# Transposes of tiles 0 to 3 of each norm issued behind the last output product of the stage before

**Trace summary.** The page is one execution under the profiler, slowest core; times in us unless marked ns, Lnnn a source line. Parts: engine busy times, 40 slices in busy tenths (PEclk is TensorE's granted clock), DMA queues, the critical chain, the costliest instruction groups (busy, mean ns, idle before and its releaser), DMA issues. The chain is left out here.

```text
span 1690.1 us, 22766 instructions
## 1 busy us (share of the span) xinstructions
PE 1588.4 (94%) x8504; PEld 1276.1 (76%) x8504; DVE 987.8 (58%) x1948; ACT 660.3 (39%) x1193; POOL 202.4 (12%) x146
## 2 busy tenths in 40 slices
PE   8688699999999999999889999999999999989998
PEld 6565487787788778876777788788878877767876
DVE  5996777766765776677433442552553346246755
ACT  4475434433343443333333332332332323426541
POOL 8321040000000000000340000000000000703330
PEclk9899999999999999999999999999999999999999
DMA  6010011101110110100111110110110100202231
GB/s 231 29 45 30 5 59 51 61 15 39 38 50 1 63 50 13 38 13 26 45 52 38 38 51 1 61 50 12 50 54 21 38 13 25 77 10 73 77 92 50
DMA packets 26023, 75.44 MB, mean 45 GB/s; under 512 B 3888, under 2 KB 4624, under 8 KB 25680
## 3 DMA queue, kind: packets, MB, share of 16 engines
q1 hardware_dynamic: 25552, 73.16, 13.0%
q0 software_dynamic: 384, 1.05, 0.2%
HBM read 72.10 MB, written 2.10 MB: 44 GB/s over the span
## 5 line engine op out<-in xcount | busy, mean ns | idle before, releaser
L83 PE MATMUL bankY<-sb_Bwo,sb_BoT 128*128 128x512 f32 x768 | 194.4, 403 | 0.3 <-DVE sb_BoT L1077 0.3
L83 PE MATMUL bankY<-sb_Dwo,sb_DoT 128*128 128x512 f32 x768 | 192.3, 399 | 0.3 <-DVE sb_DoT L1077 0.3
L83 PE MATMUL bankA<-sb_xT,sb_Bwq 128*128 128x512 f32 x768 | 190.7, 397 | 1.1 <-issue 1.1
L83 PE MATMUL bankA<-sb_xT,sb_Dwq 128*128 128x512 f32 x768 | 189.9, 396 | 0.0
L83 PEld LDWEIGHTS bankY<-sb_Bwo,sb_BoT 128*128 128x128 f32 x768 | 141.6, 190 | 42.5 <-issue 13.2
L83 PEld LDWEIGHTS bankY<-sb_Dwo,sb_DoT 128*128 128x128 f32 x768 | 139.8, 188 | 41.7 <-issue 13.3
L83 PEld LDWEIGHTS bankA<-sb_xT,sb_Bwq 128*128 128x128 f32 x768 | 142.3, 188 | 35.7 <-issue 4.4
L83 PEld LDWEIGHTS bankA<-sb_xT,sb_Dwq 128*128 128x128 f32 x768 | 142.2, 188 | 33.9 <-issue 2.7
L1008 DVE TENSOR_TENSOR sb_BqT<-bankA,sb_Btable 128x512 f32<-128x512 f32 x64 | 44.2, 691 | 151.2 <-ACT sb_Bsw L905 151.2
L1044 DVE TENSOR_TENSOR sb_xtok<-sb_xtok,bankY 128x512 f32<-128x512 f32 x128 | 87.1, 681 | 53.7 <-PE bankY L83 53.6
L905 ACT ACTIVATE sb_Bsw<-bankA 64x512 f32<-64x512 f32 x160 | 94.7, 592 | 54.9 <-PE bankA L83 51.7
(11 more groups left out here) (273 smaller groups left out, 2985.8 us busy)
## 6 DMA issues: line engine op xcount, KB each, us to landing
sb_raw<-in_w_attn SPq DMA_DIRECT2D x80, 512.0 KB, 3.5
sb_raw<-in_q_gu SPq DMA_DIRECT2D x22, 256.0 KB, 2.7
sb_raw<-in_q_d SPq DMA_DIRECT2D x11, 256.0 KB, 2.6
sb_raw<-in_wqk SPq DMA_DIRECT2D x8, 256.0 KB, 2.6
sb_rawx<-in_xT SPq DMA_DIRECT2D x4, 512.0 KB, 5.9
sb_raw<-in_ctxT SPq DMA_DIRECT2D x4, 512.0 KB, 6.2
sb_xtok<-in_x_tok SPq DMA_DIRECT2D x1, 2048.0 KB, 12.9
sb_raw<-in_ctx_tok SPq DMA_DIRECT2D x4, 512.0 KB, 3.7
```

What stands on the lines that cost most here:

```text
L83: last = nc.tensor.matmul(out, lhs, rhs, start=start and i == 0, stop=stop and i == len(pairs) - 1)
```

**Starting point.**

- time, median of 3: 1686.52 us (1686.01 to 1686.56)
- profiled execution, own time / span: 1692.06 / 1690.1 us
- mean granted TensorE clock: 0.979
- TensorE matmul / weight load busy: 1588.4 us (94%) / 1276.1 us (76%)
- VectorE / ScalarE / GpSimd busy: 987.8 (58%) / 660.3 (39%) / 202.4 us (12%)

**Task.**

```python
x = _layernorm(x + _L0_attn_ref(x, w_attn, b_attn, w_proj, b_proj))        # A: 32 heads of 16
x = _layernorm(x + _L0_xattn_ref(x, ctx, ctx, pos, mask, Wq, Wk, Wv, Wo))  # B: 32 query, 8 key heads of 128, rope
x = _layernorm(x + _L0_ffn_ref(x, base_W, router_W, lora_A, lora_B))       # C: dense product and top-2 of 8 experts
x = _layernorm(x + _L1_attn_ref(x, wq, wk, wv, wo))                        # D: as B, from x alone, window of 64
x = _layernorm(x + _L1_xattn_ref(x, ctx, Wq, bq, Wk, bk))                  # E: one head of 512
x = _layernorm(x + _L1_ffn_ref(x, gate, up, down))                         # F: gated, 1376 wide, low-rank terms
```

**Patch.** The transposes of tiles 0 to 3 stand at the end of TensorE's program of the stage before, behind its last product; those of tiles 4 to 7 stay at the head. The eight tiles go to six banks (`bankA` is taken in), tiles 6 and 7 into the banks of tiles 0 and 1. First products that write `bankA` wait until the low parts of tiles 0 to 3 are done. The high and low parts stay at the head of the stage. The norm after stage F is not transposed.

```diff
--- before.py
+++ after.py
@@ -102,7 +102,8 @@
     rstd = sb(ctx, "ln_rstd", [P, NT]); offset = sb(ctx, "ln_offset", [P, NT])
     epsilon = sb(ctx, "ln_epsilon", [P, 1])
     LN_GROUPS = [(0, 4), (4, 6), (6, 8)]
-    ln_banks = [bankT[0], bankT[1], bankY[0], bankY[1]]
+    ln_banks = [bankT[0], bankT[1], bankA[0], bankA[1], bankY[0], bankY[1], bankT[0], bankT[1]]
+    EARLY = range(4)
 
     def ln_roots(act, n, g):
         first, end = LN_GROUPS[g]
@@ -146,25 +147,25 @@
             dve.wait_ge(ln_offset, (n + 1) * len(LN_GROUPS))
             nc.vector.tensor_scalar(xtok[:, t, :], xtok[:, t, :], rstd[:, t:t + 1], offset[:, t:t + 1], ALU.mult, ALU.add).then_inc(ln_last, 1)
 
-    def ln_low_parts(dve, n):
-        for t in range(NT):
+    def ln_low_parts(dve, n, tiles=range(NT)):
+        for t in tiles:
             dve.wait_ge(ln_high, n * NT + t + 1)
-            nc.vector.tensor_tensor(xT[1][:, :, t * P:(t + 1) * P], ln_banks[t % 4][:].rearrange("p (k c) -> p k c", k=KC),
+            nc.vector.tensor_tensor(xT[1][:, :, t * P:(t + 1) * P], ln_banks[t][:].rearrange("p (k c) -> p k c", k=KC),
                                     f32(xT[0][:, :, t * P:(t + 1) * P]), ALU.subtract).then_inc(ln_low, 1)
 
-    def ln_high_parts(act, n):
-        for t in range(NT):
+    def ln_high_parts(act, n, tiles=range(NT)):
+        for t in tiles:
             act.wait_ge(ln_tr, n * NT + t + 1)
             nc.scalar.activation(xT[0][:, :, t * P:(t + 1) * P],
-                                 ln_banks[t % 4][:].rearrange("p (k c) -> p k c", k=KC), ACT.Copy).then_inc(ln_high, 1)
-
-    def ln_tensor(pe, n):
-        for t in range(NT):
+                                 ln_banks[t][:].rearrange("p (k c) -> p k c", k=KC), ACT.Copy).then_inc(ln_high, 1)
+
+    def ln_tensor(pe, n, tiles=range(4, NT)):
+        for t in tiles:
             wait_normalised(pe, n, t)
-            if t >= 4:
-                pe.wait_ge(ln_low, n * NT + t - 3)
+            if t >= 6:
+                pe.wait_ge(ln_low, n * NT + t - 5)
             for k in range(KC):
-                done = nc.tensor.transpose(ln_banks[t % 4][:, k * P:(k + 1) * P], xtok[:, t, k * P:(k + 1) * P], ident[:])
+                done = nc.tensor.transpose(ln_banks[t][:, k * P:(k + 1) * P], xtok[:, t, k * P:(k + 1) * P], ident[:])
             done.then_inc(ln_tr, 1)
 
 
@@ -436,6 +437,7 @@
                             output_last(n - LAST_CHUNK - 1)
                     attend(n)
                 output_last(NT - 1)
+                ln_tensor(pe, 0, EARLY)
 
             @block.scalar
             def _(act):
@@ -792,7 +794,7 @@
                     def project(part, x):
                         bank, (kind, n) = take(part, x), x
                         if part.order is START and not (rope and kind in "KV"):
-                            tiles = {"V": 2 * n + 2, "K": NT // 2 * (n % 2 + 1), "Q": NT // 2 * (n // 4 + 1), "S": NT // 2}[kind]
+                            tiles = {"V": max(2 * n + 2, 4), "K": NT // 2 * (n % 2 + 1), "Q": NT // 2 * (n // 4 + 1), "S": NT // 2}[kind]
                             pe.wait_ge(ln_low, norm * NT + tiles)
                         if kind == "K":
                             if part.order is START and n == 0:
@@ -841,6 +843,8 @@
                         if rope:
                             pe.wait_ge(gathered, 16 * NT)
                         for x in START:
+                            if rope and x == ("V", 0):
+                                pe.wait_ge(ln_low, norm * NT + 4)
                             if rope and x[0] == "V":
                                 flip(2 * x[1], 2 * x[1] + 1)
                             project(part, x)
@@ -873,6 +877,7 @@
                             if u % NT == NT - 1:
                                 output(part, u)
                     run(pe, start, turn)
+                    ln_tensor(pe, norm + 1, EARLY)
 
                 def projected(u, final):
 
@@ -1143,7 +1148,7 @@
                 ln_tensor(pe, 1)
                 pe.wait_ge(w_low, 1)
                 for t in range(NT):
-                    pe.wait_ge(ln_low, NT + t + 1)
+                    pe.wait_ge(ln_low, NT + max(t + 1, 4))
                     if t >= 2:
                         pe.wait_ge(a_done, 2 * (t - 1))
                     product(bankA[t % 2][:, 0:256], [x for k in range(KC) for x in three([s[:, k, tok(t)] for s in xT], [w[:, k, :] for w in war])]).then_inc(a_ready, 1)
@@ -1175,6 +1180,7 @@
                     experts(t - 2)
                 experts(NT - 2)
                 experts(NT - 1)
+                ln_tensor(pe, 2, EARLY)
 
             @block.scalar
             def _(act):
@@ -1282,6 +1288,8 @@
                         a, m, h = PIECES[n]
                         if h == 0 and m % 2 == 0:
                             pe.wait_ge(w_low, 2 * (1 - a) + m // 2 + 1)
+                        if n < 2:
+                            pe.wait_ge(ln_low, 3 * NT + 3 + n)
                         if a == 0:
                             pe.wait_ge(ln_low, 3 * NT + NT // 2 * (h + 1))
                         if n >= 2:
@@ -1324,6 +1332,7 @@
                 scores(1)
                 flip(1)
                 attend(4, 5, 6, 7)
+                ln_tensor(pe, 4, EARLY)
 
             @block.scalar
             def _(act):
```

**Estimate beforehand.** The prediction took TensorE's first product at each of five stage heads to bound the kernel: 6.1 us from B to E plus 2.4 us in F, 8.5 us, less 1.3 us for the clock, gives 7.2 us: 1679.3 us, between 1677.3 and 1682.3.

**Effect.** Change in run time: -0.35%.

| | before | after |
|---|---|---|
| time, median (7 runs each) | 1686.01 us (1684.11 to 1687.48) | 1679.62 us (1678.45 to 1681.44) |
| ratio, 95% interval | | 0.9965 [0.9954, 0.9975] |
| profiled execution, own time / span | 1692.06 / 1690.1 us | 1680.69 / 1678.9 us |
| mean granted clock | 0.979 | 0.984 |

The changed kernel is 6.4 us faster, 0.35%. The two profiled executions differ by 11.2 us, and 5.0 us of that lie in stage A ahead of anything that was changed: the same VectorE instruction of its last units starts at 195.73 us before and at 190.69 us after, and the mean clock from 150 us to the end of A is 0.91 against 0.97. That is a difference between two executions. From the boundary of stage B to the end of the span the two executions took 1480.9 and 1474.7 us, 6.2 us apart, which is close to the 6.4 us of the medians.

The account below looks back on a forecast made before the run.

Parts of the forecast that it names:

- GpSimd's first weight block: Heads of B, C, D, E: its low part, ended 4.3 us behind the boundary, limits the gain to 6.1 us together.
- evacuation by ScalarE and VectorE: Head of F: ScalarE evacuates from the boundary, high and low parts take about 3.4 us; product gains 2.4 us.
- a tile of transposes at the half clock: Stage heads: 0.85 us each, so four tiles need the same about 3.4 us as ScalarE's evacuation.
- let the clock take 1.3 us back: Earlier products may fall into the half-clock stretch: some 0.5 us lost in D and E, 0.8 us in F at most.
- the old low stretch: Stage heads: clock at 0.50 before TensorE's restart and until 5 us behind it; products there lose about half their gain.
- the early transposes may keep the clock up instead: Ends of the stages before: early transposes shorten TensorE's idle time and may hold its clock up; no size given.
- strongest way to a slower kernel: Broken work keeps half clock 4 us longer per head, costing 10 us in all: about 1688 us; slower given 0.02.

**Why the prediction was right, and where its steps were off.**

The prediction was 1679.3 us, from a gain of 7.2 us; the measured median was 1679.62 us against 1686.01 us, a gain of 6.4 us. That the time was met to 0.3 us while the gain was 0.8 us off is luck in part: the forecast started from 1686.5 us.

The main cause is that the first product of each stage starts earlier behind the stage boundary, the moment at which the stage's programs start: by 1.55, 0.89, 1.67, 1.80 and 2.58 us in the stages B to F, 8.49 us in all. Of these, 6.34 us are still there at the second result of each head (the head is the start of a stage, and its second result the moment at which its second product is taken out of PSUM, in F the start of the product behind the low-rank one). With the transposes put back to the heads, and only the six banks kept, the kernel took 1685.27 us, 1.9 us less than its kernel before of 1687.14 us; so about two thirds of the gain hang on the place of the transposes.

- The prediction let GpSimd's first weight block cap the head in B, C, D and E, with gains of 1.6, 0.9, 1.8 and 1.8 us there. That was right, and is shown. The starts moved by 1.55, 0.89, 1.67 and 1.80 us, and TensorE now waits for GpSimd there, by 1.7 us in C and E and 1.1 us in D. With the low part of that block filled with zeros in place of being computed, the first products came 3.0 to 3.8 us behind the boundary in place of 4.4 to 4.5 us, and the kernel took 1673.24 us.
- In F it let evacuation by ScalarE and VectorE set the start, 3.4 us behind the boundary in place of 5.8 us. That was right: 5.88 us became 3.30 us. With useless products that kept F's head at the full clock, TensorE waited 0.57 us for VectorE and its product still started 3.29 us behind the boundary. The prediction priced a tile of transposes at the half clock at 0.85 us, but the figure that it gave for it, 32 transposes in 5.8 us, makes 0.73 us; in the changed kernel four tiles took 3.1 us, 0.8 us each, and ended together with the evacuation.
- It let the clock take 1.3 us back, some 0.5 us in D and E and 0.8 us in F at most. The direction was right, the size and above all the place were not: this is the term that was mis-sized. From the starts to the second results 2.1 us were lost: 1.7 us in D alone, 0.3 us in B, 0.1 us in F and nothing in C and E. In D the granted clock was 1.00 (2.4 GHz) at the restart, fell to 0.50 (1.2 GHz) 1.5 us behind the boundary and stayed there up to 8.3 us, so the first product took 4.8 us in place of 3.1 us, and the head won nothing. The prediction asked only when the old low stretch, up to 5 us behind the boundary, would end; it didn't see that the stretch would come later in the changed kernel and lie under the first product. The Trainium skill, "TensorE: Matmul & The Clock Gate", section "What's actually happening", says that the clock has two states and is set by how busy the array has been recently; the traces agree on the two states, with 0.50 and 1.00 as the only values of a settled stretch.
- It held that the early transposes may keep the clock up instead. That was right in C and E, which won 2.65 of the 6.34 us. There 1.8 us of idle time were left ahead of the boundary in place of 3.55 us, and the clock stayed at 1.00 through both heads. In these two the clock alone would have sufficed: with the kernel before and two wide products that nobody uses behind each stage, C's and E's products started 4.43 and 4.42 us behind the boundary, as with the change, because at the full clock eight tiles of transposes are done by the time GpSimd is. That kernel gained 2.3 us in all (ratio 0.9986).
- In B and F the useless work won little or nothing (second results in B 13.4 us against 12.4 us before, in F 10.8 us against 11.5 us), while the change won 1.3 and 2.5 us. What is left there is that ScalarE starts at the boundary and only four tiles are transposed in the head; no run took these two apart.
- The prediction's strongest way to a slower kernel, a clock at half for 4 us longer at every head, happened in one head of five, D, for 3.8 us under its first product.

Why the clock falls in D and not in E, though both heads wait for the weights, stays open. D's head had 3.7 us of idle time ahead of it in four of the kernels, and the low stretch lay from 1.1 us ahead of the boundary to 5.7 us behind it, from 0.4 us ahead to 3.0 us behind, from 1.5 to 8.3 us behind, or was not there at all. Filling the idle time up to 0.30 us put the fall off to 5.0 us behind the boundary, but the second result still came at 12.01 us. Each head was seen in one profile per kernel, and D's second result varied between 9.2 and 12.4 us, so the exact share of D in the 2.1 us is of these executions.

**What to carry to other kernels.**

Work moved into an engine's idle time at a stage boundary gains by the next limit that is reached, so read all inputs of the first product of the next stage: here GpSimd's first weight block, ready 4.4 us behind the boundary, capped four of five gains, and zeroing its low part was worth another 6 to 8 us. TensorE has to be judged with its clock: a start that was won can be lost again in the product behind it, so read a second result of each head too. When work is added to TensorE for an experiment, use few long instructions, and look at the waits for issue and at the clock in the loops, as the count of instruction packets alone doesn't tell where the engine waits.

**What the runs showed of the hardware.**

Thirty-two more TensorE instructions a stage, in time in which TensorE was idle, made the kernel 14 us slower. The two hardware loops then waited 2.2 to 3.0 us for issue at each jump back to their start, 9.9 us in all against 1.1 us before, and behind each of the four waits the clock stood at half for 3.4 us. With 4 instructions for about the same work the waits were 2.3 us in all. The queue of instruction transfers carried 81 packets and 1.33 MB in place of 63 and 1.03 MB; the 18 further packets all lay in the loop of D, which before had run its last passes without any. But packets and waits don't go together. B's loop fetched 19 packets in the kernel before as well, with waits of 0.4 and 0.75 us. And with twelve transposes (24 instructions) added to the changed kernel behind A, C and E, D's loop fetched its 18 packets again and TensorE didn't wait there, while B's loop waited 1.8 and 2.3 us. So where the loops lie in the code seems to count; it was not varied by itself. The Trainium skill, "Runtime: NRT & Kernel Launch", section "Instruction fetch mechanics", says that a taken branch to a target outside the current window makes the engine wait for the fetch of the target page. The waits at the jumps back agree; that page and window sizes decide where they fall was not tried.

TensorE's clock can fall behind an idle time, when the engine is at work again. Of 22 heads in all profiles with 3.1 to 5.5 us of idle time ahead of the boundary, 21 had a stretch at 0.50 that reached into the head; it began between 3.7 us ahead of the boundary and 1.7 us behind it. The twelve heads of C and E with 1.8 us of idle time had none. With 2.0 to 2.4 us the clock fell in two of three heads, and with 0.3 to 0.9 us in one of three, D, 5.0 us behind the boundary.
